# Eight unused matmul products in four gaps of TensorE

**Trace summary.** The page is one execution under the profiler, slowest core; times in us unless marked ns, Lnnn a source line. Parts: engine busy times, 40 slices in busy tenths (PEclk is TensorE's granted clock), DMA queues, the critical chain, the costliest instruction groups (busy, mean ns, idle before and its releaser), DMA issues.

```text
span 117.6 us, 2474 instructions
## 1 busy us (share of the span) xinstructions
PE 105.5 (90%) x832; PEld 81.2 (69%) x832; DVE 66.3 (56%) x215; ACT 75.2 (64%) x185; POOL 43.9 (37%) x58
## 2 busy tenths in 40 slices
PE   6957997969999997999999799996998999999990
PEld 6834843656665754666665457795997999999970
DVE  6243464994689787396858934766557323112121
ACT  0327728906959765566765599969992567765750
POOL 2002233006364533954413098134790699100000
PEclk9999999977999999999999999999999999999998
DMA  3995999400000000000000000000000000110011
GB/s 52 374 370 172 358 448 448 179 8 0 0 0 0 8 0 0 6 0 0 6 0 0 0 3 0 6 3 0 2 29 31 6 31 0 31 33 0 31 33 35
DMA packets 3660, 7.94 MB, mean 68 GB/s; under 512 B 320, under 2 KB 2752, under 8 KB 3520
## 3 DMA queue, kind: packets, MB, share of 16 engines
q1 hardware_dynamic: 2304, 6.66, 15.2%
q10 hardware_dynamic: 1344, 1.13, 2.9%
HBM read 7.06 MB, written 0.72 MB: 66 GB/s over the span
## 4 chain that ended last, share of the span: by engine, by line
PE 62%; ACT 16%; DVE 12%; DMA 4%; issue 4%; SPq 1%; DVEq 0%; ACTq 0%
PE ps L1164 62%; ACT hid_slots L645 4%; DMA prm<-params 4%; DVE q_seq L916 2%; DVE ps L912 1%; ACT sq L612 1%; DVE rden L1043 1%; ACT eo_slots L653 1%; ACT L729 1%; DVE score_neg_max L946 1%; ACT rstd L615 1%; ACT q_seq L540 1%; DVE k_dec L866 1%; ACT qk_sum L635 1%; ACT k_seq L551 1%
## 5 line engine op out<-in xcount | busy, mean ns | idle before, releaser
L645 ACT ACTIVATE hid_slots<-ps,w_slots 128x177 f32<-128x177 f32 x32 | 10.3, 421 | 3.2 <-PE ps L1164 3.2
L445 POOL TENSOR_SCALAR_AFFINE_SELECT s_all<-s_all 128x256 f32<-128x256 f32 x16 | 6.8, 451 | 13.7 <-ACT s_all L593 13.7
L1043 DVE SCALAR_TENSOR_TENSOR rden<-eo_slots,gate_all,acc_sb 128x177 f32<-128x177 f32 x8 | 5.0, 630 | 11.6 <-ACT eo_slots L653 11.6
L465 POOL COPY w_slots<-expert_w 128x1029 f32 x8 | 8.2, 1055 | 9.0 <-issue 5.1
L1164 PE MATMUL ps<-k_sum,w_slots 128*128 128x177 f32 x64 | 10.9, 316 | 0.0
L1164 PE MATMUL ps<-hid_slots,w_slots 128*128 128x177 f32 x64 | 10.9, 314 | 0.0
L1164 PE MATMUL ps<-q_pair,k_dec 32*128 32x98 f32 (+1 forms) x128 | 9.2, 405 | 1.5 <-DVE k_dec L866 1.2
L1164 PE MATMUL ps<-sq,mean_tab 128*128 128x354 f32 (+2 forms) x24 | 10.3, 514 | 0.1
L1164 PEld LDWEIGHTS ps<-k_sum,w_slots 128*128 128x128 f32 x64 | 9.8, 190 | 0.6 <-POOL w_slots L465 0.4
L1164 PEld LDWEIGHTS ps<-q_pair,k_dec 32*128 32x128 f32 x128 | 6.3, 192 | 5.6 <-issue 4.1
L1164 PEld LDWEIGHTS ps<-hid_slots,w_slots 128*128 128x128 f32 x64 | 9.9, 190 | 0.4
(11 more groups left out here) (159 smaller groups left out, 238.9 us busy)
## 6 DMA issues: line engine op xcount, KB each, us to landing
expert_w<-experts SPq DMA_DIRECT2D x1, 4116.0 KB, 12.2
out<-rden SPq DMA_DIRECT2D x8, 88.5 KB, 1.7
patch_in<-patches ACTq DMA_DIRECT2D x2, 294.0 KB, 4.2
patch_in<-patches SPq DMA_DIRECT2D x2, 294.0 KB, 6.4
h<-text ACTq DMA_DIRECT2D x2, 256.0 KB, 8.2
patch_w<-w_patch SPq DMA_DIRECT2D x2, 192.0 KB, 4.0
prm<-params SPq DMA_DIRECT2D x1, 272.0 KB, 7.1
prm<-params SPq DMA_DIRECT2D x1, 256.0 KB, 5.8
```

The source lines that it names most:

```text
L445: nc.gpsimd.affine_select(low[:, j], low[:, j], [[0, 2], [1, LO]], ALU.is_ge, 0.0, base=0, channel_multiplier=-1).then_inc(late_masked, 1)
L465: nc.gpsimd.tensor_copy(w_fix[u % 8], expert_w[:, bass.ds(e, 1), :].rearrange("p a n -> p (a n)"))\
L645: nc.scalar.activation(hid[u % 3][:, c, :], hid_place(u, c), ACT.Gelu, bias=w_fix[u % 8][:, B1_AT + c:B1_AT + c + 1]).then_inc(hid_ready, 1)
L1043: dve.scalar_tensor_tensor(out=bcols(out_sb, b), in0=eo[1], scalar=gate_all[:, u:u + 1], in1=acc, op0=ALU.mult, op1=ALU.add).then_inc(acc_ ...
```

**Timings so far.**

| | before |
|---|---|
| time, median of 3 (lowest, highest) | 118.71 us (118.31, 119.7) |
| the profiled execution's own time, and its span | 119.32 us, 117.6 us |
| mean granted clock of TensorE | 0.983 |
| busy: TensorE, VectorE, ScalarE, GpSimd | 105.5, 66.3, 75.2, 43.9 us |
| chain that ended last: TensorE, ScalarE, VectorE | 62%, 16%, 12% of the span |
| TensorE idle ahead of coordinates(0), at 7.87 us | 0.68 us |
| TensorE idle ahead of manifolds(0), at 8.96 us | 0.60 us |
| TensorE idle ahead of project_q(IMG_A), at 20.60 us | 0.63 us |
| TensorE idle ahead of scores(0), at 24.50 us | 1.24 us |

**Computes.**

```python
x = patches @ W_patch + b_patch + pos_embed
coords = x @ W_coord + b_coord
K0 = jnp.sum(jnp.square(x @ W_spinor + b_spinor), axis=-1)
x_enh = (coords @ W_embed + b_embed) * K0[..., None] + x
h = jnp.concatenate([(layernorm(x_enh) * g + b) @ W_out + b_out, txt], axis=1)   # 8 x 177 x 128
q, k, v = split(layernorm(h) @ W_qkv + b_qkv)          # 8 heads of 16
q_d, k_d = (elu(q) + 1) / 4 * lam ** idx, (elu(k) + 1) * lam ** -idx
num = causal_sum(q_d, k_d, v);  den = q_d . cumsum(k_d) + 1e-6
h = h + layernorm((num / den) @ W_out + b_out) * g + b
h = h + sum over the top 2 experts of gate * gelu(gelu(layernorm(h) @ w1 + b1) @ w2 + b2)
```

**Patch.** TensorE's list gets four calls of `keep_warm`, with one, one, two and four products of 128x128 by 128x177 columns. They read the constant `ones`, write PSUM bank 3 (the first two calls) or 2 (the others), and signal and wait for nothing; nobody reads what they write.

```diff
             embed(0, SPLIT, PATCH_CHUNKS)
+            keep_warm(1, 3)
             coordinates(0)
+            keep_warm(1, 3)
             manifolds(0)
...
             project_k(TEXT_A)
+            keep_warm(2, 2)
             project_q(IMG_A)
             project_k(IMG_A)
             manifolds(1)
             values(0)
+            keep_warm(4, 2)
             scores(0)
```

**Estimate beforehand.** TensorE was taken to set the end, its clock halved after the gap ahead of the first scores. The forecast was 1.68 - 0.2 = about 1.5 us saved, to 117.2 us, range 116.3 to 118.6.

**Outcome.** Run time went down by 0.65%.

| | before | after |
|---|---|---|
| time, median of 20 (lowest, highest) | 119.03 us (118.11, 122.25) | 118.11 us (117.73, 119.21) |
| ratio after to before, 95% interval | | 0.9935 (0.9906 to 0.9964) |
| the profiled execution's own time, and its span | 119.32 us, 117.6 us | 118.08 us, 116.3 us |
| its mean granted clock | 0.983 | 0.994 |
| busy: TensorE, VectorE, ScalarE, GpSimd | 105.5, 66.3, 75.2, 43.9 us | 106.8, 66.1, 75.0, 44.1 us |

The kernel became 0.65% faster (0.36% to 0.94%), which on 119.03 us is 0.77 us; the two profiled executions differ by more, by 1.24 us (119.32 and 118.08). Executions over 1.5% above the fastest of their kernel, four of the 20 of before (119.92 to 122.25 us) and none of after, are left out of the ratio and stand in the medians.

What follows compares the result with a forecast made beforehand.

Steps and rivals of the forecast that it cites:

- the 1.24 us gap: TensorE's idle time ahead of the first scores; four products, 1.2 us, were to just fill it and hold the clock.
- The price of the half-speed stretch: First scores, centring and variance on TensorE at half clock: full clock was to save 0.66 + 0.42 + 0.60 = 1.68 us.
- The step that failed: TensorE ahead of the first scores: with the fourth gap filled the clock should hold, the 1.68 us counted in full.
- The charge of 0.2 us for overruns of the products: Added products in TensorE's gaps: 0.2 us charged on the path where they overrun, taken off the 1.68 us.
- The room behind VectorE's mask: Second scores have about 1.8 us of room after VectorE's first mask, which comes no earlier; most gain should go through.
- The way to the other side: Clock falls before the last four products: they take 2.4 us, scores 1.2 us later, 119.9 us; over 1% slower 0.09.

**Why the prediction was right about the stretch and wrong about the size.**

The prediction was 117.2 us, 1.5 us below the 118.71 us then known; measured were 118.11 us and a gain of 0.77 us by the ratio of 0.9935 (0.9906 to 0.9964). The main cause of the measured outcome: the eight products keep TensorE at full clock, which is worth 1.64 us in an execution of the kernel before whose clock falls behind the 1.24 us gap, and next to nothing in the others. Without the products 12 of 29 executions have a mean clock of 0.981 to 0.986, as the traces with one fall have (119.66 us on average), 15 have 0.994 to 0.998, as the traces without one have (118.67 us), and two lie lower still (122.06 us); with the products all 20 have 0.994 or more.

- **The price of the half-speed stretch was right.** Forecast were 1.68 us on the scores, the centring and the variance behind the gap. From the first scores to the second it was 4.81 us before and is 3.17 us after: 1.64 us. All of it arrived at the end: from the second scores to the end it is 88.3 us in both traces (117.6 - 29.31 and 116.3 - 27.97).
- **The step that failed is the one that multiplied this by one.** The prediction said that the clock should hold once the gap was filled, which it did, and booked 1.68 us for every execution, as if the gap brought the fall every time. It was read from one trace. Two other traces of the unchanged kernel, at a clock of 0.994 and 0.995, have the same gap ahead of the same instructions, scores of 1.07 us behind it, and 118.04 and 118.43 us. Of the 27 executions of before with at most one fall, 12 had it. This share of the price, 12/27 x 1.64 us, is 0.73 us, close to the 0.77 us measured; the share comes from executions beside the later runs, as the clocks of those in the result are not known.
- **The charge of 0.2 us for overruns of the products was too high.** From the coordinates to the first scores it is 16.63 us before and 16.65 after. In two traces whose clock did not fall, one with the last four products alone and one without any, it is 16.66 us in both.
- **The room behind VectorE's mask was there.** The gain could go through only as far as the second scores had room behind the first causal mask on VectorE, which could not come earlier; forecast were about 1.8 us of room, and by the trace of before it was 1.97 (27.34 to 29.31). The mask did not come earlier: it starts at 26.24 us in the trace of before and at 26.49 in that of after. It ends there at 27.56, and the second scores start at 27.97, directly behind TensorE's own work.
- **The way to the other side did not happen.** The strongest rival was that the clock falls ahead of the four last products, which would then take 2.4 us; they met a clock of 1.00, and their eight passes took 1.36 us.

A rival is excluded: that all executions fall and the products take half of the gain back. With the first four products alone the kernel took 0.9982 of the time before (0.9939 to 1.0024), not the 0.5 to 0.8 us more that this needs; with the last four alone it gained 0.6 us (0.9949, 0.9910 to 0.9988) and not 1.3 to 1.6.

The two groups of the kernel before lie only 119.66 - 118.67 = 0.99 us apart, less than the 1.64 us that a fall costs, so the executions that fall must be quicker elsewhere. The traces suggest where. In each of the eight traces of these kernels the first pass starts at 1.17 us, and the record of the granted clock in the trace begins with its rise to full speed, at 4.30 to 6.39 us. In the two traces of the unchanged kernel that fell it rose at 4.30 and 4.93 us and the coordinates started at 7.87 and 7.93; in the two that did not it rose at 5.48 and 6.19 and the coordinates started at 8.04 and 8.37. From the coordinates to the end it is 109.7 us with the one fall and 108.2 without. So an early rise seems to bring the early start and the fall together. Four traces do not prove it, and the rise alone does not decide: with the first four products alone the clock fell after a rise at 5.60 us.

Why one execution falls and the next doesn't lies outside the order of the instructions, which is the same. In the five traces of these kernels with the gap left empty the half clock began at 24.8 us, ahead of the middle of the scores; at 25.4, just ahead of the scores; at 26.1, behind them (with the first four products alone); and in two not at all. The Trainium skill, in "TensorE: Matmul & The Clock Gate", Part 1, says of the window in which the monitor that sets this clock watches TensorE that it "doesn't reset when your kernel starts", and that this is why the moment of the rise to full clock differs from run to run. The traces agree, with the rise between 4.30 and 6.39 us behind a first pass at 1.17 in each. The page also says that the clock has two levels, 1.2 and 2.4 GHz; the rows agree, with 0.50 and 1.00 and only mixtures of them over a window.

What stays open is the share of each of the four places where products were added. With the four ahead of the scores alone 3 of 12 executions stood at 0.985 or 0.986, with the other four alone 5 of 12 at 0.983 to 0.986, with all eight none of 20. The counts suggest that the earlier products do their part. A trace of the unchanged kernel at a mean clock of 0.957 had a second half-speed stretch from about 11.8 to 15.2 us, behind the gaps ahead of the coordinates and the manifolds, which the first two products fill; but no trace of a fallen execution with the last four products alone was caught, and the two partial kernels differ too little to be told apart.

**What to carry to other kernels.**

A fall of TensorE's clock in one trace is a sample, not a property of the kernel: before pricing its removal, look at the clock and the time of several executions, and multiply the price of a fall by the share of executions that have it. Here the spread of the three times known at first (118.31, 118.71, 119.7 us) and the profiled execution's 119.32 us, near the slow end of it, were the warning. Products without a use cost next to nothing in a gap that they just fill (from the coordinates to the first scores it was 16.63 us without them and is 16.65 with all eight), and what they buy is as much a narrower spread (highest time 119.21 instead of 122.25 us) as a lower median.

**What the runs showed of the hardware that was not expected.**

The column of the granted clock does not show the slow start. In the kernel after, the 12 passes of the first six products take 3.91 us, 0.33 each, and the eight passes ahead of the scores, of the same shape, 1.36 us, 0.17 each. Yet the window at the start reads 1.00, as the trace's record of the clock begins only with the rise, at 5.74 us (clock third from the end):

```profile
2.20:3.20 1.00, 1.00 (x5) 1.00 (x5) 0.91 (x3) 0.42 (x1) 0.00 (x0) 1.00 0.83 206
```

And where no stretch falls in the middle, a mean clock just below 1.0 comes from the very end, in each of the five traces that have 0.994 to 0.996: in the kernel after, the last matmul is over by 113.1 us, and the windows behind it read

```profile
113.00:114.00 1.00, 0.08 (x1) 0.00 (x0) 0.37 (x1) 0.41 (x1) 0.00 (x0) 1.00 0.29 91
114.00:115.00 1.00, 0.00 (x0) 0.00 (x0) 0.03 (x1) 0.00 (x0) 0.00 (x0) 0.98 0.00 0
115.00:116.30 1.30, 0.00 (x0) 0.00 (x0) 0.00 (x0) 0.00 (x0) 0.00 (x0) 0.50 0.23 70
```

A mean just below 1.0 is then no sign of lost time.
